# The mixing-weight spread of a mixture layer on 128 array rows in place of 32, with all step lists rewritten

## The chip, the cores and the metric

One Trainium2 chip, all 8 cores. Each core works on its own 8 of the 64 sequences and nothing passes between cores. The metric is the device time of the slowest core, in microseconds (us); lower is better. A core has five engines with a queue each: TensorE (PE in the profile, its weight loads apart as PEld), VectorE (DVE), ScalarE (ACT), GpSimd (POOL) and SyncE (SP), which issues the transfers here. Engines wait for each other on semaphores only, and each runs its own list in order.

## What is computed

Four blocks, each added to the residual stream `x` (64 x 64 x 128, float32):

```
x = x + perceiver_attention(ctx_1024, layernorm(x))   # 16 heads of 64
x = x + expert_choice_ffn(layernorm(x))               # 8 experts, each takes its top 16 of a sequence's 64 tokens
x = x + masked_attention(layernorm(x), ctx_1024, ...) # 16 heads of 8, softmax times a side input
x = x + mixture_ffn(layernorm(x))                     # the part that is changed
```

The fourth one, with 16 experts of width 64, top 2, and a shared expert of width 128:

```
shared = silu(xf @ Sg) * (xf @ Su) @ Sd
probs = softmax(xf @ Wr, axis=-1)
topk_p, topk_i = top_k(probs, 2)
cw = zeros((T, 16)).at[arange(T)[:, None], topk_i].add(topk_p)
routed = sum over e of (silu(xf @ Wg[e]) * (xf @ Wu[e]) @ Wd[e]) * cw[:, e]
out = routed + shared
```

## The kernel before, in words

The 512 tokens of a core lie in two halves of 256 (two tiles of 128 tokens each). Names in step lists: `pc` is the perceiver attention, `kv` prepares keys and values of the masked attention, `ec0`/`ec1` the expert-choice layer of each half, `as0`/`as1` scores and softmax of the masked attention, `ao0`/`ao1` its outputs, `mw` the preparation of the mixture's weights, `mg0`/`mg1` gate and up products, `mx0`/`mx1` routing, spreading and down products. `awake:n` is n matmuls over zeros that nobody reads.

The order of everything is written out by hand: `ORDER` holds for each of PE, ACT, DVE and POOL one list of steps such as `mx1:13`, and each engine runs through its list. A step waits for its own semaphores, so a step whose inputs are late holds up all that stands behind it on that engine.

The mixture layer works on 9 blocks of 128 channels; block 0 is the shared expert, blocks 1 to 8 hold two experts each. For block m of a half: step `mg:3m` on PE makes gate and up products with 6 matmuls (L1290, type fp32r, each operand split into a high and a low part), `mg:3m+1` on ACT the silu (L1300), `mg:3m+2` on DVE the product (L1310, `mg_prod`). From the routing, `mx:3` to `mx:8` on DVE and ACT give the mixing weight `cw` of every token and expert, as a high and a low part: `parts`, 128 tokens x 2 parts x 16 experts (L1461, L1463). `mx:9` on PE transposes that (L1381) into 32 rows x 256 tokens, `mx:10` on ACT copies it to `cwT` (L1420). Then for each block m from 1 to 8 a small matmul on PE, the spread (L1406), contracts those 32 rows with a 0/1 matrix `mw_sel` (32 rows x 128 channels of the block), which gives each channel its token's weight. `mx` on DVE multiplies it with `mg_prod` into `mx_hid` (L1471), and the down product on PE (L1359) adds into one bank. The spreads of half 0 have one bank (a spread waits for the `mx_hid` before it), those of half 1 have two (it waits for the one before the last). A last DVE step (L1476) adds the sum to the residual stream, and SP stores it.

The steps of block m of `mx`, for k = 12 + 3(m-1): DVE's `mx_hid` is step k, PE's spread k+1 (of block m+1 in half 0 and m+2 in half 1), PE's down product k+2. `mx:10` on PE is the down product of block 0, `mx:11` the first spread (half 1: the first two).

`mw:0` and `mw:1` on ACT convert the gate and up weights to fp32r (L1239), on POOL they make the low parts (L1248); `mw:2` converts `sel` (L1242). The weights `wg`, `wu`, `sel` and `wd` are loaded by SP in this order once the perceiver stage is over, as their memory was in use before.

Of the kernel before, what the change touches and what calls it, by code (L numbers as in the profile page):

```python
# [16 lines left out]
P = 128  # L17
# [5 lines left out]
HT = 2  # L23
# [84 lines left out]
def place_inputs(G):  # L108
# [16 lines left out]
    G.place("w2", [P, E0, 2, D])  # L125


def place_late_inputs(G, stack):

    G.place("sel", [2 * E1, E1 * F1], F32, 1, stack)  # L130
    G.place("wg", [P, BLOCKS * P], F32, 1, stack)
    G.place("wu", [P, BLOCKS * P], F32, 1, stack)
    G.place("wd", [P, BLOCKS, D], F32, 1, stack)
# [1083 lines left out]
class MixtureWeights:  # L1217
# [3 lines left out]
    def __init__(self, G, stack):  # L1221
        self.G = G
        self.sel = G.sb("mw_sel", [2 * E1, E1 * F1], FR, stack)
# [11 lines left out]
    def scalar(self, act, k):  # L1235
        if k < 2:
            name = ("wg", "wu")[k]
            self.G.wait(act, name)
            act.activation(self.high[name][:], self.G[name][:], ACT.Copy).then_inc(self.s_hi, 1)  # L1239
        else:  # L1240
            self.G.wait(act, "sel")
            act.activation(self.sel[:], self.G["sel"][:], ACT.Copy).then_inc(self.s_sel, 1)  # L1242
# [75 lines left out]
class Mixture:  # L1318
# [5 lines left out]
    def __init__(self, G, half, stack, mw, gu, small, spreads, total, norm4, before):  # L1324
# [16 lines left out]
        self.parts = sb("weight_parts", [P, HT, 2, E1])  # L1341
        self.cwT = sb("weightT", [2 * E1, HT * P], FR)
# [4 lines left out]
        self.s_hi, self.s_lo = sem("s_hi"), sem("s_lo")  # L1347
# [15 lines left out]
    def tensor(self, pe, k):  # L1363
# [14 lines left out]
        if k == 9:  # L1378
            pe.wait_ge(*self.s_lo.at(1))
            for t in range(HT):  # L1380
                mm = pe.transpose(small[0:2 * E1, t * P:(t + 1) * P], self.parts[:, t].rearrange("p k e -> p (k e)"), ident)  # L1381
# [27 lines left out]
    def scalar(self, act, k):  # L1409
# [8 lines left out]
        if k == 10:  # L1418
            act.wait_ge(*self.s_ct.at(1))
            act.activation(self.cwT[:], small[0:2 * E1, 0:HT * P], ACT.Copy).then_inc(self.s_ctc.sem, 1)  # L1420
# [58 lines left out]
    def gpsimd(self, pool, k):  # L1479
        pass  # L1480
# [18 lines left out]
    ),  # L1499
    "scalar": (  # L1500
# [7 lines left out]
    ),  # L1508
    "vector": (
# [181 lines left out]
```

## Time and profile before

| | us |
|---|---|
| three runs | 173.48, 174.88, 190.26; median 174.88 |
| the profiled execution's own time | 174.01 |
| its span, slowest core (core 6) | 172.5 |
| spans of the eight cores | 169.2 to 172.5 |
| outside the span | 1.5 |

Engines over the span: PE 156.3 busy (91%), DVE 99.4 (58%), ACT 95.6 (55%), POOL 47.1 (27%). Matmul records overlap, since a matmul is shown with its latency while the next has begun; how fast PE gets through its list is read from the distance between starts, not from the durations. "32*128" in a row means that a matmul uses 32 rows and 128 columns of the array. The granted TensorE clock is 0.98 of full speed on core 6 and at least 0.99 on the others; the stretches after 92 us show 1.00.

### The profile page before, as it was taken

The page shows a single profiled execution, that of the slowest core. Times are in us where ns is not written, and L with a number is a line of the kernel's source. Part 1 is how long each engine was busy: PE and PEld are TensorE (multiplying, and loading weights), DVE is VectorE, ACT ScalarE, POOL GpSimd, SP SyncE. Part 2 cuts the span into 40 slices and gives each one's busy share as a digit, 9 for nine tenths or more (in the row PEclk, how much of TensorE's full clock was granted, in tenths as well). Part 3 has the DMA queues.
Part 4 walks back from the last instruction along what each step waited for, and adds up shares of the span by engine and source line. Part 5 has one row for each costly group of instructions (what it writes and reads, how often), then busy time and mean ns, then how long its engine had stood idle before and what let it go on. Part 6 is the DMA issues. An engine that isn't in the chain of part 4 may idle for free.

```text
span 172.5 us, 4467 instructions; the slowest of 8 cores (169.2 to 172.5 us)
## 1 busy us (share of the span) xinstructions
PE 156.3 (91%) x1358; PEld 125.7 (73%) x1358; DVE 99.4 (58%) x300; ACT 95.6 (55%) x336; POOL 47.1 (27%) x67
## 2 busy tenths in 40 slices
PE   5579799999999999999997699999899898999993
PEld 2268679999898989879896344697476466879882
DVE  1244699554783468773124458744717876666572
ACT  0056346839738642847761356876189996137400
POOL 0020442444343853213244302309720100200000
PEclk9956999999999999999999999999999999999999
DMA  5899970000000000000000292000000000000001
GB/s 110 193 338 343 348 264 0 2 4 0 4 0 0 6 4 0 4 0 4 0 4 0 63 311 74 0 0 4 0 0 6 2 0 0 4 2 0 0 4 61
DMA packets 3670, 9.30 MB, mean 54 GB/s; under 512 B 672, under 2 KB 1312, under 8 KB 3392
## 3 DMA queue, kind: packets, MB, share of 16 engines
q1 hardware_dynamic: 3648, 9.02, 16.9%
q8 instruction: 12, 0.20, 0.5%
q14 instruction: 10, 0.08, 0.1%
HBM read 8.76 MB, written 0.26 MB: 52 GB/s over the span
## 4 chain that ended last, share of the span: by engine, by line
PE 72%; DVE 11%; issue 7%; DMA 4%; POOL 2%; ACT 1%; SPq 1%; DVEq 1%; POOLq 0%; ACTq 0%
PE bank L1290 8%; PE bank L377 7%; PE bank L316 6%; PE bank L327 6%; PE bank L1359 5%; PE bank L406 5%; PE bank L841 4%; DMA wqk<-in_wqk 4%; PE bank L393 4%; PE bank L340 3%; PE bank L421 3%; PE bank L1406 2%; PE bank L860 2%; PE bank L1146 2%; PE bank L1042 2%
## 5 line engine op out<-in xcount | busy, mean ns | idle before, releaser
L625 POOL TENSOR_TENSOR pc_probs<-pc_exp,pc_exp_rsum 128x512 f32<-128x512 f32 x16 | 16.6, 1040 | 36.7 <-DVE pc_exp_rsum L567 36.7
L464 ACT ACTIVATE pc_exp<-bank,pc_neg_max 128x128 f32<-128x128 f32 x64 | 22.6, 374 | 4.5 <-DVE pc_neg_max L560 4.4
L377 PE MATMUL bank<-pc_kvT,pc_q 128*128 128x128 f32 x128 | 17.3, 280 | 1.2 <-DVE pc_q L498 1.2
L1068 ACT ACTIVATE at_exp<-bank,at_neg_max 128x64 f32<-128x64 f32 x64 | 16.5, 347 | 1.8 <-DVE at_neg_max L1080 1.4
L377 PEld LDWEIGHTS bank<-pc_kvT,pc_q 128*128 128x128 f32 x128 | 15.7, 191 | 2.3 <-issue 1.8
L560 DVE TENSOR_REDUCE pc_neg_max<-bank 128x4 f32<-128x512 f32 x16 | 11.0, 687 | 9.6 <-PE bank L377 9.1
L479 ACT ACTIVATE pc_probsT<-bank 128x512 f32<-128x512 f32 x16 | 9.6, 601 | 7.9 <-PE bank L393 7.9
L464 ACT ACTIVATION_READ_ACCUMULATOR pc_exp<-bank,pc_neg_max 128x1 f32 x64 | 13.7, 214 | 0.0
L498 DVE COPY pc_v<-bank 128x512 f32<-128x512 f32 x16 | 10.9, 680 | 4.8 <-PE bank L327 4.8
L1300 ACT ACTIVATE mg_silu<-bank 128x256 f32<-128x256 f32 x18 | 6.7, 379 | 11.1 <-PE bank L1290 8.4
L406 PE MATMUL bank<-pc_probsT,pc_v 128*64 128x64 f32 x256 | 10.9, 227 | 0.3 <-issue 0.2
L406 PEld LDWEIGHTS bank<-pc_probsT,pc_v 128*64 128x64 f32 x256 | 8.9, 137 | 2.8 <-issue 2.0
L1106 POOL COPY at_exp_rsum_channels<-at_exp_rsum 128x128 f32<-128x128 f32 x8 | 2.3, 291 | 30.4 <-DVE at_exp_rsum L1091 28.1
L1359 PE MATMUL bank<-wd,mx_hid 128*128 128x128 f32 x64 | 10.3, 288 | 0.1
L1471 DVE TENSOR_TENSOR mx_hid<-bank,mg_prod 128x256 f32<-128x256 f32 x16 | 6.8, 423 | 5.9 <-PE bank L1406 5.3
L393 PE MATMUL bank<-cols,pc_probs 128*128 128x128 f32 x64 | 9.8, 277 | 0.0
L498 DVE COPY pc_q<-bank 128x512 f32<-128x512 f32 x12 | 8.0, 682 | 3.0 <-PE bank L316 3.0
L488 ACT ACTIVATE pc_outT<-bank 128x256 f32<-128x256 f32 x16 | 6.2, 387 | 6.3 <-PE bank L406 6.3
L316 PE MATMUL bank<-pc_kvT_hi,pc_A_hi 128*128 128x256 f32 x32 | 9.4, 295 | 0.0
L1359 PEld LDWEIGHTS bank<-wd,mx_hid 128*128 128x128 f32 x64 | 8.3, 190 | 1.5 <-issue 0.8
L340 PE MATMUL bank<-wqk 128*128 128x256 f32 x16 | 6.7, 580 | 2.8 <-DMA wqk<-in_wqk 2.8
L316 PE MATMUL bank<-pc_kvT_lo,pc_A_hi 128*128 128x256 f32 x32 | 9.0, 282 | 0.0
(181 smaller groups left out, 398.7 us busy)
## 6 DMA issues: line engine op xcount, KB each, us to landing
w<-in_w SPq DMA_DIRECT2D x2, 1024.0 KB, 12.4
wqk<-in_wqk SPq DMA_DIRECT2D x4, 384.0 KB, 7.2
wg<-in_wg SPq DMA_DIRECT2D x1, 576.0 KB, 6.0
wu<-in_wu SPq DMA_DIRECT2D x1, 576.0 KB, 7.7
wd<-in_wd SPq DMA_DIRECT2D x1, 576.0 KB, 9.4
kv<-in_kv SPq DMA_DIRECT2D x2, 256.0 KB, 6.0
wv<-in_wv SPq DMA_DIRECT2D x1, 512.0 KB, 9.3
wout<-in_wout SPq DMA_DIRECT2D x1, 512.0 KB, 9.9
```

The costliest lines, as they stand in the source:

```text
L316: mm = pe.matmul(bank[:, e * 256:(e + 1) * 256], w[:, h, :], x[:, lat[0], lat[1]], start=(n == 0), stop=(n == 2))
L340: mm = pe.matmul(bank[r][:, k * 256:(k + 1) * 256], G["wqk"][:, pair, 0, :], G["wqk"][:, pair, 1:3].rearrange("p e d -> p (e d)"), start=T ...
L377: mm = pe.matmul(bank[c % 2][:, k * P:(k + 1) * P], self.q[:, b, h:h + 2, :], self.kvT[:, b, :], start=True, stop=True)
L393: mm = pe.transpose(self.t_bank(t)[:, k * P:(k + 1) * P], self.pn[t % 2][:, k, :], G["ident"])
L406: mm = pe.matmul(bank[4][e * DH0:(e + 1) * DH0, k * S:(k + 1) * S], self.v[o % 4][:, (2 * k + e) * DH0:(2 * k + e + 1) * DH0], self.pT[o % ...
L464: e = act.activation(self.ex[i][:, k, :], bank[i][:, k * P:(k + 1) * P], ACT.Exp, bias=self.nmax[i][:, k:k + 1], scale=-1.0, accum_out=sel ...
L498: dve.tensor_copy(dst, src).then_inc(self.s_qv_dve, 1)
L560: dve.tensor_reduce(self.nmax[c % 2][:], bank[c % 2][:].rearrange("p (k j) -> p k j", k=4), AX, ALU.min).then_inc(self.s_mx, 1)
L625: pool.tensor_tensor(self.pn[n % 2][:], self.ex[n % 2][:], self.rz[n % 2][:].unsqueeze(2).to_broadcast((P, 4, P)), ALU.mult).then_inc(self ...
L1068: e = act.activation(self.ex[i][:, j, :], bank[i][:, j * S:(j + 1) * S], ACT.Exp, bias=self.nmax[i][:, j:j + 1], scale=-1.0, accum_out=Non ...
L1290: mm = pe.matmul(bank[:, i * HT * P:(i + 1) * HT * P], w[name][:, cols], z[:], start=(n == 0), stop=(n == 2))
L1359: mm = pe.matmul(self.total[:, t * D:(t + 1) * D], hid[:, t * P:(t + 1) * P], self.G["wd"][:, m, :], start=(m == 0 and t == 0), stop=(m == ...
```

## The change

The spread contracts 128 rows in place of 32. `parts` has 8 x 16 columns in place of 2 x 16; columns 2 x 16 and up are zero, set once at the start by a new POOL step (`mx0:0`, `mx1:0`), for which PE waits on a new semaphore in `mx:9`. The transposes of `mx:9` are 128 tokens to 128 rows in place of 32. `mw_sel` has 128 rows, the same 32 four times, which come by four transfers of 32 rows in place of one. The copies `cwT` and `mw_sel` on ACT run over 128 rows. All four step lists are written anew.

```diff
-    G.place("sel", [2 * E1, E1 * F1], F32, 1, stack)
+    G.place("sel", [P, E1 * F1], F32, 1, stack)
...
-        self.sel = G.sb("mw_sel", [2 * E1, E1 * F1], FR, stack)
+        self.sel = G.sb("mw_sel", [P, E1 * F1], FR, stack)
...
-            self.G.wait(act, "sel")
+            act.wait_ge(self.G.loaded["sel"][0], 16 * P // (2 * E1))
...
-        self.parts = sb("weight_parts", [P, HT, 2, E1])
-        self.cwT = sb("weightT", [2 * E1, HT * P], FR)
+        self.parts = G.parts[half]
+        self.cwT = sb("weightT", [P, HT * P], FR)
...
         if k == 9:
+            pe.wait_ge(self.s_blank, 1)
             pe.wait_ge(*self.s_lo.at(1))
             for t in range(HT):
-                mm = pe.transpose(small[0:2 * E1, t * P:(t + 1) * P], self.parts[:, t].rearrange("p k e -> p (k e)"), ident)
+                mm = pe.transpose(small[:, t * P:(t + 1) * P], self.parts[:, t].rearrange("p k e -> p (k e)"), ident)
...
-            act.activation(self.cwT[:], small[0:2 * E1, 0:HT * P], ACT.Copy).then_inc(self.s_ctc.sem, 1)
+            act.activation(self.cwT[:], small[:, 0:HT * P], ACT.Copy).then_inc(self.s_ctc.sem, 1)
...
     def gpsimd(self, pool, k):
-        pass
+        if k == 0:
+            pool.memset(self.parts[:, :, 2:], 0.0).then_inc(self.s_blank, 1)
...
-        "mx1:26 mx1:25 mx1:28:29 mx1:32 mx1:35 "
+        "mx1:23 mx1:22 mx1:26 mx1:25 mx1:28:29 mx1:32 mx1:35 "
...
-    for name in ("wg", "wu", "sel", "wd"):
+    for name in ("wg", "wu"):
         G.load(sp, name)
+    for i in range(P // (2 * E1)):
+        sp.dma_start(G["sel"][2 * E1 * i:2 * E1 * (i + 1)], G.A["sel"]).then_inc(G.loaded["sel"][0], 16)
+    G.load(sp, "wd")
```

In the changed kernel the numbers of these lines are higher by one to two (the spread is L1408, the down product L1360, gate and up L1291). The number in a name is the half (`mx1`), the digit at the end of a name the buffer; `order` counts one matmul where a float32 one appears twice in the trace.

PE, in the last stage, from the end of block 7's gate and up products of half 1: the down product of block 1 stands ahead of two spreads side by side.

```order
L1290 MATMUL bank1<-mg1_zT_lo,mw_wu_high 128x256
L1359 MATMUL bank7<-wd,mx1_hid1 128x128 x2
L1406 MATMUL bank5<-mx1_weightT,mw_sel 128x256
L1406 MATMUL bank2<-mx1_weightT,mw_sel 128x256
L1359 MATMUL bank7<-wd,mx1_hid0 128x128 x2
L1290 MATMUL bank3<-mg1_zT_hi,mw_wg_high 128x256
```

The same place in the changed kernel:

```order
L1291 MATMUL bank1<-mg1_zT_lo,mw_wu_high 128x256
L1408 MATMUL bank5<-mx1_weightT,mw_sel 128x256
L1360 MATMUL bank7<-wd,mx1_hid1 128x128 x2
L1360 MATMUL bank7<-wd,mx1_hid0 128x128 x2
L1408 MATMUL bank2<-mx1_weightT,mw_sel 128x256
L1291 MATMUL bank3<-mg1_zT_hi,mw_wg_high 128x256
```

The pair of spreads is taken apart: one stands ahead of the down products, one behind them.

PE, where half 1 enters the mixture layer: the transposes of its normalised tokens (`norm4_1_z`), and what stands between them and its first gate product.

```order
L1406 MATMUL bank2<-mx0_weightT,mw_sel 128x256
L1369 MATMUL bank5<-cols,norm4_1_z 128x128 x2
L1359 MATMUL bank4<-wd,mx0_hid1 128x128 x2
L754 MATMUL bank6<-zero 128x512 x3
L1375 MATMUL bank5<-cwr,mx1_zT 128x16 x2
L1290 MATMUL bank3<-mg1_zT_hi,mw_wg_high 128x256
```

The same place in the changed kernel:

```order
L1370 MATMUL bank5<-cols,norm4_1_z 128x128 x2
L1408 MATMUL bank2<-mx0_weightT,mw_sel 128x256
L1360 MATMUL bank4<-wd,mx0_hid1 128x128 x2
L1408 MATMUL bank2<-mx0_weightT,mw_sel 128x256
L1376 MATMUL bank5<-cwr,mx1_zT 128x16 x2
L1291 MATMUL bank3<-mg1_zT_hi,mw_wg_high 128x256
```

Two spreads of half 0 now stand behind the transposes, and the three matmuls over zeros have gone from here to an earlier place.

ACT, in the masked attention of half 0, behind the exponentials of the first two of its four batches (8 each):

```order
L1068 ACTIVATE at_exp<-bank,at_neg_max 128x64 x8
L1068 ACTIVATE at_exp,at_exp_sum<-bank,at_neg_max 128x64 x8
L885 ACTIVATE ec_xg<-bank 128x8x32
L1178 ACTIVATE ao_exp_rsumT<-bank 128x128
L1068 ACTIVATE at_exp<-bank,at_neg_max 128x64 x8
```

The same place in the changed kernel:

```order
L1069 ACTIVATE at_exp<-bank,at_neg_max 128x64 x8
L1240 ACTIVATE mw_wg_high<-wg 128x1152
L1240 ACTIVATE mw_wu_high<-wu 128x1152
L886 ACTIVATE ec_xg<-bank 128x8x32
L1179 ACTIVATE ao_exp_rsumT<-bank 128x128
L1069 ACTIVATE at_exp,at_exp_sum<-bank,at_neg_max 128x64 x8
L1069 ACTIVATE at_exp<-bank,at_neg_max 128x64 x4
```

Both weight conversions, the copy of the gathered tokens of `ec1` and one copy of `ao0` now stand ahead of the exponentials of the third batch.

## Rows read from the trace of the kernel before

**Rows 1.** The profile page: engines; chain that ended last; one transfer.

```profile
PE 156.3 (91%) x1358; PEld 125.7 (73%) x1358; DVE 99.4 (58%) x300; ACT 95.6 (55%) x336; POOL 47.1 (27%) x67
...
PE 72%; DVE 11%; issue 7%; DMA 4%; POOL 2%; ACT 1%; SPq 1%; DVEq 1%; POOLq 0%; ACTq 0%
...
wd<-in_wd SPq DMA_DIRECT2D x1, 576.0 KB, 9.4
```

**Rows 2.** Busy time by stretch: length, PE, PEld, DVE, ACT, POOL, clock, DMA, GB/s.

```profile
126.00:147.00 21.00, 19.05 (x128) 13.10 (x128) 13.76 (x44) 18.73 (x68) 1.38 (x5) 1.00 0.01 2
147.00:172.50 25.50, 22.49 (x158) 19.32 (x157) 14.36 (x51) 8.20 (x18) 0.94 (x2) 1.00 0.04 12
```

**Rows 3.** Groups of instructions by line and shape: busy us, mean ns, idle before.

```profile
L1406 PE MATMUL bank<-mx_weightT,mw_sel 32*128 32x256 f32 x16 | 4.9, 348 | 0.8 <-ACT mx_weightT L1420 0.5 <-DVE mx_hid L1471 0.2
...
L723 POOL MEMSET kv_values<- 128x1024 f32 x1 | 1.0, 957 | 0.0
```

**Rows 4.** Timeline of PE, a single spread in a dense stretch: start, duration, what.

```profile
149.55 0.61 PE L1359 MATMUL bank<-wd,mx_hid 128*128 128x128 f32 x4
150.09 0.38 PE L1406 MATMUL bank<-mx_weightT,mw_sel 32*128 32x256 f32 x1
150.39 0.39 PE L1290 MATMUL bank<-mg_zT_hi,mw_wg_high 128*128 128x256 f32 x1
150.61 0.28 PE L1290 MATMUL bank<-mg_zT_hi,mw_wg_low 128*128 128x256 f32 x1
150.73 0.28 PE L1290 MATMUL bank<-mg_zT_lo,mw_wg_high 128*128 128x256 f32 x1
```

**Rows 5.** Timeline of PE, down products into gate products without a spread.

```profile
156.96 0.61 PE L1359 MATMUL bank<-wd,mg_prod 128*128 128x128 f32 x4
157.33 0.37 PE L1290 MATMUL bank<-mg_zT_hi,mw_wg_high 128*128 128x256 f32 x1
157.53 0.28 PE L1290 MATMUL bank<-mg_zT_hi,mw_wg_low 128*128 128x256 f32 x1
```

**Rows 6.** Timeline of PE, the first and second spread of half 0, with waits.

```profile
136.60 0.35 PE L1406 MATMUL bank<-mx_weightT,mw_sel 32*128 32x256 f32 x1 [0.51 <-ACT mx_weightT L1420]
...
137.70 0.35 PE L1406 MATMUL bank<-mx_weightT,mw_sel 32*128 32x256 f32 x1 [0.16 <-DVE mx_hid L1471]
```

**Rows 7.** Timeline of ACT, first and last row of a stretch without idle time.

```profile
127.03 1.02 ACT L1056 ACTIVATE at_queries<-bank,kv_bq,cols 128x256 f32<-128x256 f32 x2
...
142.50 1.28 ACT L1300 ACT_TABLE_LOAD   x1
```

**Rows 8.** Timeline, masked attention of half 0: third batch on ACT, output on PE.

```profile
107.01 0.31 ACT L1068 ACTIVATE at_exp<-bank,at_neg_max 128x64 f32<-128x64 f32 x1 [1.41 <-DVE at_neg_max L1080]
...
119.28 1.13 PE L1167 MATMUL bank<-kv_wo,ao_outT 128*128 128x128 f32 x8
```

**Rows 9.** Timeline of the last stage, all engines: the points between which the sum is made.

```profile
146.65 1.13 PE L1167 MATMUL bank<-kv_wo,ao_outT 128*128 128x128 f32 x8 [0.36 <-DVE ao_outT L1197]
...
149.72 0.72 POOL L167 TENSOR_TENSOR norm_rstd<-norm_vareps,minus_half 128x2 f32<-128x2 f32 x1
...
151.05 0.60 DVE L172 TENSOR_SCALAR norm_z<-resid,norm_meanvar,norm_rstd 128x128 f32<-128x128 f32 x2
...
153.63 0.36 PE L1290 MATMUL bank<-mg_zT_hi,mw_wg_high 128*128 128x256 f32 x1
...
159.62 0.19 DVE L1463 TENSOR_TENSOR mx_weight_parts<-mx_weight,mx_weight_parts 128x32 f32<-128x32 f32 x1
...
160.36 0.38 PE L1381 MATMUL bank<-cols,mx_weight_parts 128*32 128x128 f32 x2
...
168.45 0.42 DVE L1471 TENSOR_TENSOR mx_hid<-bank,mg_prod 128x256 f32<-128x256 f32 x1 [0.20 <-PE bank L1359]
...
169.82 0.42 DVE L1476 TENSOR_TENSOR resid<-bank,resid 128x256 f32<-128x256 f32 x1 [0.94 <-PE bank L1359]
```

**Rows 10.** Timeline of SP, the issue of the last weight transfer.

```profile
96.95 2.02 SPq L101 DMA_DIRECT2D wd<-in_wd  x1
```

More of the change, by code:

```diff
@@ L125, in place_inputs @@
     G.place("w2", [P, E0, 2, D])
+    G.parts = [G.sb(f"mx{half}_weight_parts", [P, HT, P // E1, E1]) for half in range(2)]
 def place_late_inputs(G, stack):
-    G.place("sel", [2 * E1, E1 * F1], F32, 1, stack)
+    G.place("sel", [P, E1 * F1], F32, 1, stack)
     G.place("wg", [P, BLOCKS * P], F32, 1, stack)
@@ L1346, in __init__ @@
         self.s_v = sem("s_v", 2 * HT + 3)
-        self.s_hi, self.s_lo = sem("s_hi"), sem("s_lo")
+        self.s_hi, self.s_lo, self.s_blank = sem("s_hi"), sem("s_lo"), G.sem(f"mx{half}_s_blank")
         self.s_ct, self.s_ctc = sem("s_ct"), sem("s_ctc")
```

60 rows, old and new, of the table ORDER are left out of this document.

## The prediction

> **What bounds the kernel now.** I read the page first, then the busy time by stretch, then the timeline of PE around the spreads. PE is busy 91% of the span and 72% of the chain that ended last is PE's [rows 1], so what shortens PE's list can shorten the time. But not everywhere. From 126 to 147 us ACT is busy 18.73 of 21 us [rows 2], and between the queries at 127.03 and the table load at 142.50 it has no idle time [rows 7]: there ACT sets the pace and PE waits for it. From 147 on ACT is busy a third of the time and PE 22.49 of 25.5 us [rows 2]: there PE's list is the path, cut by a few waits.
>
> **What a spread costs.** The row of the spread gives 348 ns [rows 3], but a matmul's duration is latency; the cost is in the starts. In [rows 4] a down product starts at 149.55, a spread follows at 150.09, a gate product at 150.39, the next at 150.61: 1.06 us. The same stands without the spread in another place: down product at 156.96, gate product at 157.33, the next at 157.53, 0.57 us [rows 5]. A further matmul of 256 columns at full pace takes 150.73 - 150.61 = 0.12 us [rows 4]. So with a spread that cost no more than its columns the first stretch would be 0.57 + 0.12 = 0.69 us. The excess is 1.06 - 0.69 = 0.37 us, and [rows 4] show it on both sides: 0.30 from the spread to its successor in place of 0.12, and more ahead of it. What differs is the shape, 32*128 among 128*128. I take it that PE empties itself when the shape changes, and that a spread of shape 128*128 costs 0.12.
>
> The Trainium skill, "TensorEngine Tiling (Array Packing)", section Key Properties, says that changing the tiling mode drains the engine; the excess of 0.37 us in [rows 4] against [rows 5] agrees. The Trainium skill, "TensorE: Matmul & The Clock Gate", in its table on why this matters, says that a single matmul with 32 rows takes the same time as with 128. By that alone the widening would bring nothing; that is the second rival below.
>
> **The sum.** Sixteen spreads stand in twelve places: eight single ones in half 0, and four pairs in half 1, a pair paying the excess once (each place costs about 0.37). The ceiling is 12 x 0.37 = 4.4 us. What of it counts depends on the stage. I go by four stretches, between points of the trace.
>
> *Up to the output product of the masked attention of half 1 (L1167 at 146.65 [rows 9]).* Four places lie here, beside waits: the first spread waits 0.51 us for ACT, the second 0.16 for DVE [rows 6]. ACT's list is the path, and 0.37 us less on PE is only a longer wait. I count 0 for them (bounds 0 and 4 x 0.37 = 1.5). The new order moves one silu on ACT behind the exponentials, and two more things earlier on. I followed the new lists by hand through this stretch with the durations and waits of the trace: the output product comes about 0.35 us earlier, with one down product less done by then.
>
> *From there to the first gate product of half 1, 153.63 - 146.65 = 6.98 us [rows 9].* The path is not PE's queue but the norm: residual, POOL's power (ends 149.72 + 0.72 = 150.44), z on DVE, transposes, copies. Three places in PE's queue save 1.1 us here that mostly cover nothing. But z started at 151.05, 0.6 us after POOL's end, since an `mx_hid` that had waited for a spread stood ahead of it on DVE. In the new lists a gate/up product stands there, whose inputs are in early. I count 0.5 (0 to 0.6).
>
> *From there to the transposes of the mixing weights, 160.36 - 153.63 = 6.73 us.* One place (0.37). The weights themselves are ready at 159.62 + 0.19 = 159.81, 6.2 us after the gate product, through DVE and ACT, and no spread is in that chain. So PE can gain only down to about 6.5: 0.2.
>
> *From the transposes to the last residual step, 169.82 - 160.36 = 9.46 us.* Four pairs, 4 x 0.37 = 1.5. Here the loop spread, `mx_hid`, down product is tight: the last `mx_hid` waits for PE and DVE's last step waits 0.94 us for the last down product [rows 9]. Taking the pairs apart lets a down product run while DVE makes the next `mx_hid`. I take 1.2 (0.6 to 1.8), as the last two products keep their waits.
>
> *Before 126 us* there are no spreads, only the new order. PE is dense up to 92 us, so little is to be had. In the masked attention of half 0 the new ACT list puts two conversions ahead of the third batch's exponentials (107.01 before [rows 8], about 109.6 now), and the top-k chain of `ec1` comes 1.4 us earlier in return; the output product at 119.28 [rows 8] comes at about 119.1. I count 0.2 (-0.8 to 0.8) for this part.
>
> Sum: 0.2 + 0.35 + 0.5 + 0.2 + 1.2 = 2.45 us.
>
> **What the change adds.** Two zero fills on POOL of 192 elements a partition; one of 1024 takes 957 ns [rows 3], so at most 0.2 to 0.3 us each. The first lies ahead of POOL's wait for the first transfers, the second in the perceiver stage, where POOL is mostly idle: 0, and 0.3 if that cover is gone. Three more issues on SP, all ahead of `wd`: `wd` was issued at 96.95 [rows 10] and landed 9.4 us later [rows 1], at 106.4; three issues more, at most 2.02 us each [rows 10], and 384 KB more make it 114 at worst, and its first use is behind 126 us: 0. PE's new wait is on something done a hundred us before: 0. The transposes fill 128 columns in place of 32 and lose a change of shape of their own: between -0.1 and +0.1 us each, taken as 0. Copies on ACT go by columns and keep theirs.
>
> The profiled execution took 174.01 us, 1.5 outside the span; its sum is 174.01 - 2.45 = 171.6 us. The median of the runs shown, 174.88, is 0.9 above that execution, and its lowest is 0.5 below; I take 174.0 as the time before.
>
> **The rivals.**
> *The ceiling is reached.* Waits that my hand run leaves may be filled by the new order: all 12 places count, 4.4 us, 169.6 us. For it: PE's work from 126 us on leaves several us of idle time. Against: [rows 6, 7], and the weights' chain of 6.2 us. Chance 0.24.
>
> *The change doesn't do what it says.* The excess would be bound to something else, the first matmul after a change of data or a wait, or the width of the rows would not matter; then only the order is left, some 0.5 us, 173.5 us. Against: [rows 5] pass from float32 to fp32r with 0.20 us to the next start in place of 0.30 and then 0.22. Chance 0.17.
>
> *The middle loses: slower.* POOL now makes the low part of `wg` ahead of the third batch's reciprocal copy of half 0 and that of `wu` ahead of the fourth's, some 2.65 us each, and ACT's third batch is 2.6 us later. By my hand run the fourth copy is there at 116.7, and its reader on PE at 117.5: 0.8 us of slack. If these steps start 0.8 us later than I put them, every further us is lost; at 4 us (both low parts behind the batch in front of them) 3.2 are lost against 2.45 gained: 174.8 us. Over 2% slower would need 6 us there. Chance 0.07.
>
> My forecast has 0.52.
>
> **The numbers.** Forecast 171.6 us, and by its own bounds 169.9 to 173.0. With the ceiling at 169.6 and the unchanged case at 173.5 the range that leaves out 2 in 10 is 169.4 to 173.6. Two per cent, about what a measurement of this kernel can tell from no change, is 3.5 us: under 170.5. The ceiling case lies there for the most part (0.20 of 0.24), of the forecast about 0.10; faster 0.30. Slower by over 2% (177.5) only the far end of the last rival, 0.03. Within 2%: 0.67.
>
> **What would show it.** Spread rows read 128*128, with 0.12 us to the next start and no excess on either side; if 0.30 stays, the price was not the shape's. ACT still without idle time between the queries and the table load behind the exponentials, and the output product of half 1 at about 146.1. From there to the first gate product about 6.5 us, from the mixing weights' transposes to the last residual step about 8.3. If the first of these stretches is below 6, or the last below 7.7, the ceiling case is at work. If L1168 of half 0 comes behind 120 us, with PE waiting on the reciprocal copy, the middle has lost. A granted clock below 1.00 behind 92 us would make all of this void.

## The result: 0.5% slower

The changed kernel takes 174.99 us in the median, the kernel before 174.37 in the same runs (20 each). The ratio is 1.0046, interval 1.0025 to 1.0066: some 0.8 us slower. The ratio and its interval leave out executions in a slower state, in which the cores of one die or both take longer (190.26 us before, 190.27 changed). The forecast was 171.6 us, with a range of 169.4 to 173.6.

The page of the changed kernel's profile (busy time of the engines; the chain that ended last), against [rows 1]:

```profile
PE 153.1 (88%) x1354; PEld 124.6 (72%) x1358; DVE 100.2 (58%) x300; ACT 95.2 (55%) x336; POOL 47.1 (27%) x69
...
PE 62%; DVE 12%; issue 9%; ACT 6%; DMA 4%; POOL 3%; SPq 1%; DVEq 1%; POOLq 0%; ACTq 0%
```

PE is busy 3.2 us less than before, and its share of the chain fell from 72% to 62%: PE's list is shorter and waits more. Busy time by stretch, against [rows 2]:

```profile
126.00:147.00 21.00, 17.33 (x116) 12.21 (x116) 13.41 (x42) 18.18 (x67) 2.30 (x6) 1.00 0.01 2
147.00:172.50 25.50, 22.62 (x178) 20.78 (x178) 16.04 (x55) 8.71 (x21) 0.94 (x2) 1.00 0.04 12
```

The spread itself is as announced. Its group, and one place in the timeline, against [rows 3] and [rows 4]:

```profile
L1408 PE MATMUL bank<-mx_weightT,mw_sel 128*128 128x256 f32 x16 | 5.1, 341 | 1.4 <-ACT mx_weightT L1422 1.0 <-DVE mx_hid L1473 0.4
```

```profile
157.13 0.36 PE L1408 MATMUL bank<-mx_weightT,mw_sel 128*128 128x256 f32 x1
157.33 0.28 PE L1291 MATMUL bank<-mg_zT_hi,mw_wg_high 128*128 128x256 f32 x1
157.45 0.28 PE L1291 MATMUL bank<-mg_zT_hi,mw_wg_low 128*128 128x256 f32 x1
```

From the spread to the next start 0.20 us and then 0.12, in place of 0.30 and then 0.22. [Rows 5] show a 0.20 of the same size without any spread, between the first two gate products behind a down product, so it is not the spread's shape that makes it.

Where the time went shows when the program is cut into stretches between the same instructions of every kernel. The table gives medians over the eight cores of each profiled execution. "Front" runs from the first L317 matmul to the start of the last perceiver output product (L422; line numbers are those of the changed kernel, in the kernel before they are one or two lower), "middle" to the output product of the masked attention of half 0 (L1168), "attention" to that of half 1, "to the weights" to the transposes of half 1's mixing weights (L1383), "tail" to the last residual step.

| kernel | lists | rows | front | middle | attention | to the weights | tail | ratio to before |
|---|---|---|---|---|---|---|---|---|
| before | old | 32 | 77.28 | 26.44 | 27.39 | 13.70 | 9.46 | 1 |
| changed | new | 128 | 80.08 | 25.87 | 27.14 | 13.59 | 8.52 | 1.0046 |
| e1 | old | 128 | 77.35 | 26.43 | 27.41 | 13.41 | 8.61 | 0.9910 |
| e2 | new | 32 | 80.05 | 25.87 | 27.73 | 14.27 | 10.03 | 1.0230 |
| e3 | old front, new rest | 128 | 77.32 | 25.83 | 27.14 | 13.59 | 8.49 | 0.9874 |
| e4 | new front, old rest | 128 | 80.00 | 26.12 | 27.41 | 13.42 | 8.61 | 1.0075 |
| e15 | as e3 | 64 | 77.34 | 25.82 | 27.76 | 14.28 | 10.04 | 1.0101 |
| e16 | as e3 | 32 | 77.27 | 25.82 | 27.77 | 14.29 | 10.02 | 1.0149 |

The four stretches behind the front give 0.57 + 0.25 + 0.11 + 0.94 = 1.87 us. The front loses 2.80, and there is no spread in it; in all the stretches are 0.93 us longer.

### The profile page after: what moved, and what is told of

It reads as the page before. It is cut to its first block, busy times and chain, and to the rows that moved or that the text cites. A ratio compares the mean times of both kernels' runs of the same rounds, so it can differ in the third digit from the quotient of the medians.

```text
span 173.1 us, 4470 instructions; the slowest of 8 cores (171.1 to 173.1 us)
## 1 busy us (share of the span) xinstructions
PE 153.1 (88%) x1354; PEld 124.6 (72%) x1358; DVE 100.2 (58%) x300; ACT 95.2 (55%) x336; POOL 47.1 (27%) x69
## 4 chain that ended last, share of the span: by engine, by line
PE 62%; DVE 12%; issue 9%; ACT 6%; DMA 4%; POOL 3%; SPq 1%; DVEq 1%; POOLq 0%; ACTq 0%
PE bank L378 7%; PE bank L1291 7%; PE bank L328 6%; PE bank L317 5%; PE bank L407 4%; PE bank L422 4%; PE bank L842 4%; DMA wqk<-in_wqk 4%; PE bank L1360 4%; PE bank L394 3%; PE bank L341 3%; PE bank L1043 2%; ACT pc_exp L465 2%; ACT at_exp L1069 2%; DVE norm_z L173 1%
## 5 line engine op out<-in xcount | busy, mean ns | idle before, releaser
L1360 PE MATMUL bank<-wd,mx_hid 128*128 128x128 f32 x64 | 9.7, 282 | 0.4 <-DVE mx_hid L1473 0.4
L1043 PE MATMUL bank<-kv_keys_by_pair,at_queries 128*128 128x512 f32 x16 | 8.6, 618 | 1.3 <-ACT at_exp L1069 1.3
L317 PE MATMUL bank<-pc_kvT_hi,pc_A_hi 128*128 128x256 f32 x32 | 9.3, 290 | 0.0
L1360 PEld LDWEIGHTS bank<-wd,mx_hid 128*128 128x128 f32 x64 | 8.3, 190 | 1.2 <-issue 0.9
```

The costliest lines, as they stand in the source:

```text
L317: mm = pe.matmul(bank[:, e * 256:(e + 1) * 256], w[:, h, :], x[:, lat[0], lat[1]], start=(n == 0), stop=(n == 2))
L1043: pe.matmul(bank[b % 2][:], self.qx[:, b].rearrange("p j s -> p (j s)"), kv.kx[:, mine].rearrange("p j s -> p (j s)"), start=True, stop=False)
L1360: mm = pe.matmul(self.total[:, t * D:(t + 1) * D], hid[:, t * P:(t + 1) * P], self.G["wd"][:, m, :], start=(m == 0 and t == 0), stop=(m == ...
```

## The experiments

**Rows and lists apart.** Theory A: the new lists lose in the front, the wide rows gain. Theory B: the wide rows cost something themselves (fills, transfers, waits).

e1 is the kernel before with 128 rows; its lists are the old ones with the two fills put in:

```diff
-        "pc:-1 pc:5 pc:10 pc:15 pc:20 kv:0 pc:25 pc:30 pc:35 pc:40
+        "mx0:0 pc:-1 pc:5 pc:10 pc:15 pc:20 kv:0 pc:25 pc:30 pc:35 mx1:0 pc:40
```

> The step lists of before, with the 128 rows (and the two zero fills in POOL's list). Theory A (the new lists lose about 2.6 us in the perceiver stage, the rows gain): the perceiver stage as before (last output product at 92.8 minus the start of the first query product, 77.5 us), no excess around the spreads, 2.0 to 3.0 us gained behind 147 us: ratio 0.983 to 0.989. Theory B (the wide rows, the fills or the transfers cost something themselves, the lists are neutral): ratio 1.00 or above.

Measured: 172.73 us, 0.991 (0.988 to 0.9941), 1.6 us faster. The front stays at 77.35, so fills, transfers and PE's new wait cost nothing there. The gain is 0.85 us in the tail and 0.29 ahead of it. PE at one spread between a down product and gate products, the case of [rows 4], on core 6:

```profile
151.28 0.60 PE L1360 MATMUL bank<-wd,mx_hid 128*128 128x128 f32 x4
151.64 0.36 PE L1408 MATMUL bank<-mx_weightT,mw_sel 128*128 128x256 f32 x1
151.84 0.28 PE L1291 MATMUL bank<-mg_zT_hi,mw_wg_high 128*128 128x256 f32 x1
151.96 0.28 PE L1291 MATMUL bank<-mg_zT_hi,mw_wg_low 128*128 128x256 f32 x1
```

From the down product to the second gate product 0.68 us, where [rows 4] have 1.06 and the forecast had 0.69. So the price at such a place is gone; but over the whole list it brings 1.1 us, not the 2.0 to 3.0 of theory A, and the ratio stands above its range.

e2 is the changed kernel with 32 rows (no fills, one transfer of `sel`):

> The new step lists with the spread on 32 rows as before, no zero fill and one transfer of sel. Theory A: 2.6 us lost in the perceiver stage, and in the last stage the excess of 0.37 us per place is paid at more places than before, since the pairs are taken apart: ratio 1.015 to 1.025. Theory B: as before, 0.995 to 1.005.

Measured: 178.96 us, 1.023 (1.0145 to 1.0315). Front 80.05: the loss is there without one wide row. B has fallen. The ratio holds more than the lists: by the stretches the kernel is 3.7 us longer than before, by the ratio 4.0, and two of the eight profiled cores show a fall of the clock (last section).

e3 takes the old lists up to the masked attention of half 0 and the new ones from there; e4 the reverse:

(The cut is at as0:0 on PE, as0:1 on ACT, ec1:0 on DVE and POOL.)

> 128 rows; lists of before up to the last perceiver step, new lists from there. Theory A: the loss of the front goes, the gain of the rest stays: 0.8 - 2.6 = -1.8 us, ratio 0.988 to 0.992. Theory B: as the changed kernel, 1.004.

> 128 rows; new lists up to the last perceiver step, lists of before from there. Theory A: 2.6 us lost in front, 2 to 3 us gained by the rows behind: ratio 0.998 to 1.004. Theory B: 1.00 or above, with the loss of the front present only if the fills make it.

Measured: e3 172.14 us, 0.9874 (0.9832 to 0.9916), the fastest kernel of the case; e4 175.44 us, 1.0075 (1.0047 to 1.0103). The front follows the front's lists and nothing else: 77.3 with the old ones, 80.0 with the new. The size in e4 was missed as in e1: behind the front the rows bring 1.4 us to the old lists, not 2 to 3, so its ratio stands above theory A's range too. e3 lies just below its range.

**Where in the front.** Three places of the changed kernel's timeline looked guilty. PE, around the transposes for the first expert-choice stage (before, PE has no wait here), and DVE, which makes their input:

```profile
67.89 0.40 PE L328 MATMUL bank<-pc_wv_hi,pc_kvT_lo 128*128 128x512 f32 x1
68.13 0.40 PE L328 MATMUL bank<-pc_wv_lo,pc_kvT_hi 128*128 128x512 f32 x1
69.42 0.41 PE L811 MATMUL bank<-cols,norm_z 128*128 128x128 f32 x2 [0.90 <-DVE norm_z L173]
```

```profile
67.36 0.87 DVE L716 TENSOR_TENSOR kv_values<-bank,rows 64x256 f32<-64x256 f32 x2
68.25 1.02 DVE L173 TENSOR_SCALAR norm_z<-resid,norm_meanvar,norm_rstd 128x128 f32<-128x128 f32 x2
```

POOL, where a key copy stands ahead of probabilities that could have been made 4 us earlier:

```profile
54.70 0.69 POOL L738 TENSOR_SCALAR kv_keys_by_pair<-kv_keys,cols 128x512 f32<-128x512 f32 x1 [5.17 <-DVE kv_keys L706]
55.36 2.04 POOL L626 TENSOR_TENSOR pc_probs<-pc_exp,pc_exp_rsum 128x512 f32<-128x512 f32 x2
```

Each got its own repair:

```diff
-POOL (e5):  pc:35 mx1:0 kv:0 kv:2 pc:40
+POOL (e5):  pc:35 mx1:0 kv:0 pc:40 kv:2
-PE (e6):    pc:56 ec0:2 pc:65 ec0:4
+PE (e6):    pc:56 pc:65 ec0:2 ec0:4
-POOL (e8):  the new list up to as0:8
+POOL (e8):  the old list up to there
-DVE (e13):  pc:60 pc:51 kv:2 ec0:1 pc:56
+DVE (e13):  pc:60 pc:51 ec0:1 kv:2 pc:56
-ACT (e14, with the moves of e5 and e13):  pc:38 pc:42 pc:43 pc:45
+ACT (e14, with the moves of e5 and e13):  pc:38 pc:42 pc:45 pc:43
```

> The changed kernel with one step of POOL's list moved: the first key copy by pair (kv:2, L738) stands behind the probabilities of slot 8 (pc:40) and no longer ahead of them. In the changed kernel POOL sits idle 5.17 us for the keys there, and the probabilities whose reciprocal was there at 50.7 us start at 55.36. Theory P (the loss in the front hangs on this one step of POOL): about 2 us come back, ratio to the kernel before 0.990 to 0.997. Theory Q (PE has other work queued there; it shows only the 0.36 us by which PE waits at 57.8): 0.3 to 0.5 us come back, ratio 1.001 to 1.004. Theory R (the loss is PE's own order): nothing comes back, 1.003 to 1.007.

> The changed kernel with one step of PE's list moved: the transposes of the first expert-choice stage (ec0:2, L811) stand behind the transposes of slot 13's probabilities (pc:65) and no longer ahead of them. In the changed kernel PE waits 0.90 us there for z on DVE. Theory R (PE's own order loses at that place): the 0.9 us come back, ratio 0.997 to 1.001. Theory P or S (what is late is the chain behind PE, and the wait moves to the next step that needs it): under 0.3 us comes back, ratio 1.003 to 1.006.

> The changed kernel with POOL's list alone as it was before up to the masked attention of half 0 (both zero fills kept); PE, ACT and DVE keep the new lists. Theory P (POOL's new order makes the loss): most of the 2.8 us in the front come back, ratio 0.987 to 0.993. Theory R (PE, ACT and DVE lose it together): at most 0.8 us comes back, ratio 1.000 to 1.006.

> The changed kernel with one step of DVE's list moved: z of the first expert-choice stage (ec0:1, L173) stands ahead of the copy of the second values (kv:2, L716) and no longer behind it. In the changed kernel PE waits 0.90 us at L811 for that z; z starts 68.25, right behind the values' 0.88 us at 67.36, and itself takes 1.02 us for two. Theory D (that order on DVE is what PE waits for): some 0.8 us come back, front 79.2 in place of 80.1, ratio to the kernel before 0.998 to 1.001. Rival (the power on POOL or the statistics are the late ones, or PE waits at the next place instead): under 0.3 us, front 79.8 or more, ratio 1.003 to 1.006.

> As the run before, and two further moves: the first key copy by pair on POOL behind the probabilities of slot 8 (kv:2 behind pc:40), and the exponentials of slot 9 on ACT ahead of the output copy of slot 8 (pc:45 ahead of pc:43). The move on POOL alone brought nothing, as it seems because ACT then stood at the output copy, in front of the exponentials. Theory D (several short waits, each with two causes one behind the other): the 0.45 us at 57.3 come back on top of the 0.8 of the run before, front 78.8, ratio 0.995 to 0.999. Rival (each wait mended comes back elsewhere): front 79.2 or more and no better than the run before.

| | front | ratio to before | interval |
|---|---|---|---|
| changed | 80.08 | 1.0046 | 1.0025 to 1.0066 |
| e5, POOL one move | 80.06 | 1.0011 | 0.9983 to 1.0039 |
| e6, PE one move | 79.90 | 1.0041 | 1.0015 to 1.0067 |
| e8, POOL old | 80.03 | 1.0016 | 0.9991 to 1.0042 |
| e13, DVE one move | 79.78 | 1.0045 | 1.0016 to 1.0073 |
| e14, three moves | 80.27 | 1.0059 | 1.0026 to 1.0093 |

No repair brings more than 0.3 of the 2.8 us. The ratios of e5 and e8 look better than their fronts, but the stretches behind are those of the changed kernel too, and the intervals overlap with its own; I go by the fronts. By them e5 and e8 bear out theory R, e6 theory P or S, and in e13 and e14 the rival holds. The timelines of PE show what each wait became. With the transposes moved back (e6) PE waits one step later, for their copy:

```profile
66.99 0.41 PE L811 MATMUL bank<-cols,norm_z 128*128 128x128 f32 x2
68.02 0.58 PE L817 MATMUL bank<-cwr,ec_zT 128*128 128x8 f32 x4 [0.62 <-ACT ec_zT L879]
```

With z made first (e13) z is done at 67.71 + 0.60 = 68.31, 1.0 us earlier, and PE waits for the step that had to make room:

```profile
69.35 0.41 PE L811 MATMUL bank<-cols,norm_z 128*128 128x128 f32 x2 [0.57 <-DVE kv_values L716]
```

With the exponentials ahead of the output copy (e14) it is the output copy that is late:

```profile
54.90 0.69 PE L407 MATMUL bank<-pc_probsT,pc_v 128*64 128x64 f32 x16 [0.56 <-ACT pc_outT L489]
```

And in e5, where the probabilities come early, the exponentials behind them stay held: ACT has the output copy of the slot before in front of them, idle for 3 us.

```profile
54.27 0.38 ACT L489 ACTIVATE pc_outT<-bank 128x256 f32<-128x256 f32 x1 [3.02 <-PE bank L407]
```

**By pieces.** At three points all four lists have done the same steps in both orders: at the start, at slot 8 (pc:42 on PE), at the first expert-choice product (ec0:4). Whole pieces of all four lists can be swapped between them. e12 has the old order in the first two pieces, e11 in the first, e17 in the second alone.

> The changed kernel with all four lists as before up to the first expert-choice product (ec0:4 on PE, some 55 us into the span from PE's start), and the new lists from there. By the progress of PE against its first matmul the new lists are 0.2 us behind at the first key product (37.0 against 37.2), 2.0 behind at ec0:4, and 2.8 at the last output product of the perceiver. Theory T (the loss lies between those two points): 2.0 us come back, front 78.0 us in place of 80.1, ratio 0.991 to 0.995. Rival U (the loss at ec0:4 is only an order of work that is made good later, and the true loss is behind it): front 79.3 or more, ratio above 0.998.

> The changed kernel with the four lists as before from the start to slot 8 of the perceiver (pc:42 on PE), and new from there. Against a clean pace the new lists lose 0.4 us at the transposes of the probabilities at 35.4 (wait for POOL) in this piece. Theory M (the loss is spread: a little here, most between slot 8 and the first expert-choice product): front 79.6 to 79.9 in place of 80.1, ratio to the kernel before 1.001 to 1.005. Rival N (the early piece sets up the late one, so that the waits behind it vanish with it): front 78.5 or less, ratio below 0.997.

> The changed kernel with only the piece from slot 8 (pc:43 on PE) to the first expert-choice product (ec0:4) in the old order: 22 steps of PE, 17 of ACT, 16 of DVE, 2 of POOL; everything ahead of it and behind it as in the changed kernel. Theory M: this piece carries the 0.45 us at 57.3 and the 1.07 at 68.1, so front 78.2 to 78.6, ratio 0.994 to 0.998, and with the run before it adds up to the 2.2 us of both pieces together. Rival N: front 79.5 or more, ratio above 1.000.

| old order in | front | gained | ratio to before | interval |
|---|---|---|---|---|
| start to slot 8 (e11) | 79.56 | 0.52 | 1.0011 | 0.9982 to 1.0039 |
| slot 8 to ec0:4 (e17) | 78.53 | 1.55 | 0.9951 | 0.9924 to 0.9979 |
| both (e12) | 77.84 | 2.24 | 0.9924 | 0.9895 to 0.9953 |
| whole front (e3) | 77.32 | 2.76 | 0.9874 | 0.9832 to 0.9916 |

The pieces add up (0.52 + 1.55 = 2.07 against 2.24) and the remaining 0.5 us lies behind ec0:4. So the loss is not one wait with an echo, but several short ones, more than half of them in the 22 steps of PE behind slot 8. Two late starts of the changed kernel are about as large as that piece: 1.29 us from 68.13 to 69.42 (above), where the matmul ahead of it, of the same shape, takes 0.24 to the next start, and the 0.80 us ahead of the scores at 58.14, where the same four transposes took 0.44 at 30.32. PE there:

```profile
30.32 0.60 PE L394 MATMUL bank<-cols,pc_probs 128*128 128x128 f32 x4
30.76 1.06 PE L378 MATMUL bank<-pc_kvT,pc_q 128*128 128x128 f32 x8
...
57.34 0.66 PE L394 MATMUL bank<-cols,pc_probs 128*128 128x128 f32 x4
58.14 1.13 PE L378 MATMUL bank<-pc_kvT,pc_q 128*128 128x128 f32 x8
```

The excesses are 1.29 - 0.24 = 1.05 and 0.80 - 0.44 = 0.36, together 1.41 beside the 1.55. That these two are the places is argued from their size.

e12 came out as theory T said and e17 as theory M did; the front of e11 is at the edge of theory M's range. Which of PE, ACT and DVE would alone make the loss was not tried; POOL alone does not (e8).

**The price of the rows.** e15 and e16 are e3 with 64 and 32 rows (`sel`, `parts`, `cwT`, the transposes).

> The kernel with the old lists in front and the new ones from the masked attention on (the best so far, 0.9874), with 64 rows in the spread in place of 128. Theory A (what costs is any change of the tile's shape): as with 32 rows, spread rows read 64*128 with 0.30 us to the next start, tail about 10.0 us, ratio 1.002 to 1.008. Rival (the price goes by the rows left out): the start behind a spread lies halfway, near 0.2 us, tail about 9.2, ratio 0.994 to 0.999. Rival (64 rows cost nothing): ratio 0.985 to 0.990.

> The same lists with 32 rows in the spread, as in the kernel before, no zero fill and one transfer of the matrix in place of four. Theory A: the rows are worth in these lists what they are worth in the new ones, 1.023 against 1.0046, so 3.2 us: ratio 1.004 to 1.008, front 77.3, tail 10.0. Rival (the rows' worth in the new lists came from the new front too): under 2 us, ratio below 1.000.

Measured: e15 174.98 us, 1.0101 (1.0019 to 1.0182); e16 176.38 us, 1.0149 (1.0101 to 1.0197). PE in the tail with 64 rows:

```profile
161.10 0.38 PE L1409 MATMUL bank<-mx_weightT,mw_sel 64*128 64x256 f32 x1
161.41 0.39 PE L1292 MATMUL bank<-mg_zT_hi,mw_wg_high 128*128 128x256 f32 x1
161.63 0.28 PE L1292 MATMUL bank<-mg_zT_hi,mw_wg_low 128*128 128x256 f32 x1
```

0.31 us to the next start and then 0.22, as with 32 rows; the stretches of e15 and e16 behind the front are equal to 0.02 us. Half the rows does not halve the price, so it is the change of shape that costs, not the rows left out. The row's duration says nothing of it: 0.38 with 32 or 64 rows, 0.36 with 128. The same two spreads in the same lists, with 32 rows (e16):

```profile
161.21 0.38 PE L1408 MATMUL bank<-mx_weightT,mw_sel 32*128 32x256 f32 x1
161.52 1.16 PE L1361 MATMUL bank<-wd,mx_hid 128*128 128x128 f32 x8
162.61 0.38 PE L1408 MATMUL bank<-mx_weightT,mw_sel 32*128 32x256 f32 x1
162.92 0.39 PE L1292 MATMUL bank<-mg_zT_hi,mw_wg_high 128*128 128x256 f32 x1
163.15 0.27 PE L1292 MATMUL bank<-mg_zT_hi,mw_wg_low 128*128 128x256 f32 x1
```

and with 128 (e3):

```profile
159.40 0.36 PE L1408 MATMUL bank<-mx_weightT,mw_sel 128*128 128x256 f32 x1
159.59 1.06 PE L1360 MATMUL bank<-wd,mx_hid 128*128 128x128 f32 x8
160.41 0.37 PE L1408 MATMUL bank<-mx_weightT,mw_sel 128*128 128x256 f32 x1
160.61 0.28 PE L1291 MATMUL bank<-mg_zT_hi,mw_wg_high 128*128 128x256 f32 x1
160.73 0.29 PE L1291 MATMUL bank<-mg_zT_hi,mw_wg_low 128*128 128x256 f32 x1
```

From the first spread to the last row 1.94 us against 1.33: 0.61 for three changes of shape, 0.2 each. A place has two, so about 0.4, as [rows 4] gave. The tails came as theory A said, but both ratios stand above its ranges (up to 1.008). By the stretches e15 is 1.0 us and e16 0.9 us longer than the kernel before, which would be 1.006 and 1.005, inside them; the last section has what lies between.

**The best version again.** The e3 kernel, for a narrower interval:

> The best kernel so far (old front, new lists from the masked attention on, 128 rows) once more, for a narrower interval: ratio 0.986 to 0.990 by the first. By the stages alone (front as before, the rest 2.06 us shorter) it would be 0.988; if the first interval was lucky, up to 0.992.

Measured: 172.17 us, 0.9884 (0.9855 to 0.9913), 2.0 us faster than before. It beats both kernels. Against e1 the intervals overlap; by the stretches it is 152.4 us against 153.2.

## Why the prediction was wrong

*The spread's price: right, one of its signs was not.* 0.37 us a single place, made by the shape. It is gone with 128 rows (0.68 us in e1 for 1.06) and whole with 64. But the next start comes after 0.20 us, where I had 0.12, and between other neighbours a part stays: in the changed kernel a spread at 164.17 stands 0.18 us behind a gate product and 0.19 ahead of a down product, with 128 rows. The Trainium skill, "TensorEngine Tiling (Array Packing)", section Key Properties, says that a change of tiling mode drains the engine; the 0.61 us for three changes of shape (e16 against e3) agree. The Trainium skill, "TensorE: Matmul & The Clock Gate", in its table on why this matters, says that a single matmul with 32 rows takes the time of one with 128. That holds here for the duration of the row (0.38 us against 0.36) and not for the list around it, where the place costs 0.4 us more.

*What the places bring in time: too high for the old lists.* The ceiling of 12 x 0.37 = 4.4 us was counted in the old order, and there the wide rows bring 1.1 us (e1).

*Before 126 us: this step failed.* The forecast had 0.2 us gained (bounds -0.8 to 0.8), with the sentence that PE is dense up to 92 us, so little is to be had. That looks at one side only. Where an engine is dense, a new order can gain little, but it can lose: every step that another engine brings late is a pause that was not there. The measured terms are -2.80 in the front and +0.57 in the middle. I followed the new lists by hand through the masked attention and the last stage, and left the front out, though most of the list's changes stand in it. The bound of 0.8 us on the loss had no row behind it.

*The middle, step by step.* ACT's third batch of half 0 starts at 111.90, where I put it at 109.6; less the 2.7 us by which the changed kernel is late there, it is 109.2. The output product follows at 121.36:

```profile
121.36 1.13 PE L1168 MATMUL bank<-kv_wo,ao_outT 128*128 128x128 f32 x8
```

My sign for "the middle has lost" was this row behind 120 us. It is, and the middle has gained 0.57 us (25.87 against 26.44), without a wait for the reciprocal copy. A sign in absolute time takes in all that lies ahead; it should have been a distance.

*Half 1's attention:* 0.25 for 0.35. ACT has no idle time between the queries and the table load behind the exponentials, as in [rows 7]:

```profile
129.09 1.02 ACT L1057 ACTIVATE at_queries<-bank,kv_bq,cols 128x256 f32<-128x256 f32 x2 [0.91 <-PE bank L1032]
...
144.33 1.28 ACT L1301 ACT_TABLE_LOAD   x1
```

*To the first gate product: 0.13 for 0.5.* The timeline of all engines of the changed kernel, against [rows 9]:

```profile
148.47 1.13 PE L1168 MATMUL bank<-kv_wo,ao_outT 128*128 128x128 f32 x8
...
151.57 0.72 POOL L168 TENSOR_TENSOR norm_rstd<-norm_vareps,minus_half 128x2 f32<-128x2 f32 x1
...
152.40 0.60 DVE L173 TENSOR_SCALAR norm_z<-resid,norm_meanvar,norm_rstd 128x128 f32<-128x128 f32 x2
...
154.65 0.35 PE L1408 MATMUL bank<-mx_weightT,mw_sel 128*128 128x256 f32 x1 [0.37 <-DVE mx_hid L1473]
...
155.32 0.36 PE L1291 MATMUL bank<-mg_zT_hi,mw_wg_high 128*128 128x256 f32 x1
...
161.65 0.19 DVE L1465 TENSOR_TENSOR mx_weight_parts<-mx_weight,mx_weight_parts 128x32 f32<-128x32 f32 x1
```

The named cause is mended: z starts 0.11 us after POOL's end, where it was 0.6. But 155.32 - 148.47 = 6.85 us, against 6.98: PE's last spread of half 0 now stands behind the transposes, ahead of the logits and the gate product, and waits 0.37 us for its `mx_hid`. z starts 3.93 us behind the output product, for 4.40 before, and from z to the gate product it is 2.92 us, for 2.58: most of the gain on DVE was given back to PE's queue. The old lists do better here with wide rows alone: this stretch is 6.68 us in e1.

*To the transposes of the weights:* none for 0.2. From 155.32 the weights' chain ends at 161.65 + 0.19 = 161.84, 6.5 us later (before 6.2). The transposes follow at 162.06, 6.74 us behind the gate product, for 6.73. That the weights' chain decides is not shown: PE does the same matmuls as before in this stretch, and no row of it has a wait marked. The 0.37 us of the one place went into two longer distances: eight down products at 156.12 take 1.01 us to the next start, 0.89 before, and from the down products at 160.63 to the gate product at 161.28 it is 0.65 us, where [rows 5] have 0.37. What holds PE there stays open.

*The tail: 0.94 for 1.2,* inside its bounds. That the pairs had to be taken apart for it is not so: with the old lists and their pairs (e1) the tail is 8.61, with the new 8.52.

*What the change adds: right, nothing.* The fills take 260 ns each; `wd` is issued at 102.16 and lands 8.7 us later, at 110.9, under the bound of 114:

```profile
L1483 POOL MEMSET mx_weight_parts<- 128x192 f32 x2 | 0.5, 260 | 0.4 <-POOLq L1625 0.4
```

```profile
102.16 0.42 SPq L101 DMA_DIRECT2D wd<-in_wd  x1
```

*The rivals.* Of the three only the slower one had the sign, at 0.07, and for the wrong place: it priced a wait behind POOL's low parts. The condition of the second, a price not bound to the shape, is refuted by e1 and e15. The terms behind the front add to 2.45 - 0.2 = 2.25 forecast and 1.87 - 0.57 = 1.30 measured, or 1.87 with the middle; the front took all of it and 0.9 more.

**Rows and lists do not add.** Over all stretches the rows alone give 1.06 us (e1). The new rest alone, with 32 rows, gives 0.62 in the middle and loses 0.38, 0.59 and 0.56 in the three behind it, so that in all the kernel is 0.90 longer (e16 against before). Both together give 1.90 (e3). In the tail the new rest has its spreads in six places, the old one in four, and with 32 rows each place pays its changes of shape: it reads as an order for a spread that costs nothing.

## What to carry over

When a table of steps is written anew together with a local change, price each stretch of the table by itself, the ones without the change above all; here the new order lost most where PE was dense. Swap whole pieces between points where all engines have done the same steps: that places a loss to half a microsecond a piece, while mending the wait that the profile shows most plainly brought at most 0.3 us of 2.8, since two or three engines were late behind one another at each. A small matmul among full ones costs the change of shape, 0.4 us a place here, and padding its contraction with zeros takes that away for a 0.26 us fill made long before. What this brings in time depends on the order around it: 1.1 us in the old lists, 2.9 in the new ones behind the front.

## What the runs showed of the hardware

**The clock in the middle of the kernel.** By the stretches behind the front the rows are worth 2.86 us in e3's lists (e16 against e3), by the ratios 0.0275 x 173.9 = 4.8. A fall of the granted clock stands beside the rest. With the new rest and fewer than 128 rows, five of 24 profiled cores (two in e2, one in e15, two in e16) have a stretch between 132 and 150 us at the lower level, 1.2 GHz; in the kernel before and in all profiles with 128 rows none has one between 90 and 165 us. The fall costs time in the stretch "attention": 30.44 and 30.52 us on cores 5 and 4 of e16, for 27.75 to 27.78 on its other six; 30.41 and 30.48 on the two of e2, for 27.73; 29.34 on the one of e15, for 27.75 to 27.80. Their other stretches are like those of the other cores to 0.15 us. Core 5 of e16 is its slowest, 174.8 us, and the slowest core without the fall has 173.1: 1.7 us, beside the 1.9 between 4.8 and 2.86. Core 5 of e16, busy time by stretch, then the same core of e3:

```profile
128.00:136.00 8.00, 5.26 (x25) 3.08 (x23) 5.44 (x22) 7.90 (x30) 0.29 (x1) 1.00 0.01 4
136.00:144.00 8.00, 8.00 (x45) 5.68 (x43) 4.33 (x11) 5.42 (x28) 1.27 (x3) 0.57 0.00 0
```

```profile
128.00:136.00 8.00, 5.31 (x34) 3.18 (x33) 6.19 (x24) 7.94 (x34) 0.50 (x2) 1.00 0.02 4
136.00:144.00 8.00, 7.48 (x72) 5.86 (x71) 5.88 (x16) 5.97 (x24) 1.37 (x4) 1.00 0.00 0
```

Ahead of it PE is busy for 5.3 of 8 us in both, so the busy share of that stretch does not tell them apart. Nor does PE's idle time within one program: its longest wait there is 1.3 us on the cores of e16 that fall and on those that don't. What does was not tried, and that the fall makes up the difference in the other executions too is only argued.

**The clock at the start.** Some cores spend the stretch from 8 to 16 us at the lower clock. Core 6 of the changed kernel:

```profile
12.00:16.00 4.00, 4.00 (x16) 3.38 (x15) 2.35 (x5) 2.01 (x5) 0.00 (x0) 0.59 1.02 326
```

Such a core (mean clock 0.98 in the list of cores) has a span of 172.4 us with the kernel before, one at 1.00 has 170.4 (means over the cores of its runs beside the experiments). In 66 of those 77 runs there is at least one such core, and in 63 one of them was the slowest. The time of the kernel is for the most part that of such a core. That the clock alone makes the late start is not shown: in the changed kernel core 3, at 1.00 all through, starts its first L317 matmul at 15.19 us, core 6 at 15.41, the others between 13.35 and 14.83. So single times scatter by up to 2 us for a reason that no list touches, and stretches measured from the first matmul on tell kernels apart to 0.1 us where the times do not.

**DVE beside POOL.** Two z steps of 128 x 128 on DVE take 0.60 us, but 1.02 at 68.25 of the changed kernel, where POOL makes probabilities from 67.90 on. In e13 the same two, ahead of POOL's step, take 0.60 (in the changed kernel the row stands above):

```profile
67.71 0.60 DVE L173 TENSOR_SCALAR norm_z<-resid,norm_meanvar,norm_rstd 128x128 f32<-128x128 f32 x2
```

Over all profiles of this case one such z instruction takes 0.33 to 0.35 us where POOL does nothing (968 of them), and 0.75 to 0.77 where POOL's key copy (L738) runs beside it all the time (112).
